# A gather-bound graph kernel: four units instead of three gather raw rows of x, and the source logits of the third and fourth move into the loop's first two turns

## The edit

`RAW` becomes 4. Units 0 and 1 get their source logits ahead of the loop, as before. Units 2 and 3 get them inside the loop's turns 0 and 1: on TensorE after `own_part` of the next unit and ahead of its `fronts`, on ScalarE ahead of `strip_of` of the next unit. In turn 1 the block waits for the copy of unit 0's sums, as it writes into the same PSUM bank. The late blocks use other banks for their transposes, and the small matmul of the test on the edges (`outside`) moves behind the first unit's `mosts`.

```diff
--- before.py
+++ after.py
@@ -102,7 +102,7 @@
     NXG = len(XGROUPS)
     assert XPART % 6 == 0
 
-    RAW = 3
+    RAW = 4
 
     SPREADS = [0, RING, 36, 68, 100, NU]
 
@@ -510,7 +510,11 @@
         raw_space = x_tab[0:D, XPART - 8:XPART, :].rearrange("p b c -> p (b c)")
         raw_t = [raw_space[:, 4 * P * k:4 * P * k + 4 * P] for k in range(2)]
         raw_turned = [bank_t[0:D, 512 * ((k + NXG) % 2):512 * ((k + NXG) % 2) + 4 * P] for k in range(2)]
-        raw_bank = (bank_s, bank_c, bank_h)
+        raw_bank = (bank_s, bank_c, bank_s, bank_s)
+        raw_turned_late = (bank_c[0:D, 0:4 * P], bank_h[0:D, 0:4 * P])
+
+        def raw_turned_of(r):
+            return (raw_turned if r < 6 else raw_turned_late)[r % 2]
 
         hot_b = [t[:, :].bitcast(BF16)[:, 0:UE] for t in hot_t]
 
@@ -1772,7 +1776,7 @@
                     act.wait_ge(x_turned, NXG + r + 1)
                     if r >= 2:
                         act.wait_ge(coef_made, NXG + r - 1)
-                    nc.scalar.activation(raw_t[r % 2], raw_turned[r % 2], ACT.Copy).then_inc(x_copied, 1)
+                    nc.scalar.activation(raw_t[r % 2], raw_turned_of(r), ACT.Copy).then_inc(x_copied, 1)
                 act.wait_ge(coef_made, NXG + 3 * u + 3)
                 nc.scalar.activation(rows_g[:, G * u:G * u + G, D + 1:GW],
                                      raw_bank[u][:, 0:G * H].rearrange("p (j h) -> p j h", h=H), ACT.Copy).then_inc(x_kept, 1)
@@ -1817,8 +1821,9 @@
                 one_hots_turned(p, unit(0))
                 one_hots_turned(p, unit(1))
                 if p == 0:
-                    for u in range(RAW):
-                        raw_coefs(u)
+                    raw_coefs(0)
+                    raw_coefs(1)
+                    act.wait_ge(x_kept, NXG + 2)
                 strip_of(p, unit(0))
                 raise_logits(p, unit(0))
                 for c in units(act, TAIL):
@@ -1826,6 +1831,9 @@
                         keep_sums(p, c.plus(-1))
                     if not c.below(2):
                         row_turn(p, c.plus(-2))
+                    if p == 0 and c.below(RAW - 2):
+                        raw_coefs(c.u + 2)
+                        act.wait_ge(x_kept, NXG + c.u + 3)
                     strip_of(p, c.plus(1))
                     one_hots_turned(p, c.plus(2))
                     if not c.below(2):
@@ -2010,7 +2018,7 @@
                 def turn_raw(r):
                     pe.wait_ge(x_copied, NXG + r - 1)
                     for i in range(4):
-                        turn = nc.tensor.transpose(raw_turned[r % 2][:, P * i:P * i + P], rows_g[:, 4 * r + i, 0:D], ident[:, :])
+                        turn = nc.tensor.transpose(raw_turned_of(r)[:, P * i:P * i + P], rows_g[:, 4 * r + i, 0:D], ident[:, :])
                     turn.then_inc(x_turned, 1)
 
                 pe.wait_ge(first_in[u], 16)
@@ -2032,10 +2040,7 @@
             raw_coefs(1)
             pe.wait_ge(rel_kept, 5)
             pe.wait_ge(base_in, 2)
-            raw_coefs(2)
             pe.wait_ge(x_kept, NXG + 2)
-            pe.wait_ge(outside_ready, 1)
-            nc.tensor.matmul(bank_c[0:1, 0:12], ones[:, 0:1], outside[:, :], start=True, stop=True).then_inc(outside_summed, 1)
 
             def own_part(p, c):
 
@@ -2122,9 +2127,19 @@
                 own_part(p, unit(0))
                 fronts(p, unit(0))
                 mosts(NU * p, unit(0))
+                if p == 0:
+                    pe.wait_ge(outside_ready, 1)
+                    nc.tensor.matmul(bank_c[0:1, 0:12], ones[:, 0:1], outside[:, :], start=True, stop=True)\
+                        .then_inc(outside_summed, 1)
+                    pe.wait_ge(test_step, 26)
                 for c in units(pe, TAIL):
                     n = NU * p + c.u
                     own_part(p, c.plus(1))
+                    if p == 0 and c.below(RAW - 2):
+                        if c.at_least(1):
+                            pe.wait_ge(sums_kept, 1)
+                        raw_coefs(c.u + 2)
+                        pe.wait_ge(x_kept, NXG + c.u + 3)
                     if not c.below(2):
                         extend_row(p, c.plus(-2))
                     fronts(p, c.plus(1))
```

## The program it belongs to

```python
xw = (x @ W).reshape(n, H, D)
a_src = jnp.einsum('nhc,hc->nh', xw, att_src)
a_dst = jnp.einsum('nhc,hc->nh', xw, att_dst)
logits = jax.nn.leaky_relu(a_src[src] + a_dst[dst], NEG_SLOPE)
m = jax.ops.segment_max(logits, dst, num_segments=n)
ex = jnp.exp(logits - m[dst])
s = jax.ops.segment_sum(ex, dst, num_segments=n)
alpha = ex / (s[dst] + EPS)
msg = xw[src] * alpha[..., None]
out = jax.ops.segment_sum(msg, dst, num_segments=n)
return out.mean(axis=1) + bias
# out = _gat(x, ...) + (x @ lW1 + lb1), relu, a second layer like it, residual, layer norm;
# then att = relu([x[src], x[dst]] @ W_lin.T + b_lin), a softmax over each node's edges per channel,
# the weighted sum of [x[src], x[dst]], @ W_out.T + b_out, residual, layer norm
```

## Baseline

| | before |
|---|---|
| time, median of 3 runs | 5976.36 us (5975.43 to 5976.38) |
| the profiled execution's own time | 5976.43 us |
| its span | 5974.6 us |
| GpSimd (POOL) busy | 4437.3 us, 74% |
| TensorE matmul busy | 3912.7 us, 65% |
| VectorE (DVE) busy | 3694.1 us, 62% |
| ScalarE (ACT) busy | 2956.9 us, 49% |
| 4653 gathers (L1076): busy, mean of one | 4393.4 us, 944 ns |

### One profiled run, no edit

The page is one execution under the profiler, slowest core; times in us unless marked ns, Lnnn a source line. Parts: engine busy times, 40 slices in busy tenths (PEclk is TensorE's granted clock), DMA queues, the critical chain, the costliest instruction groups (busy, mean ns, idle before and its releaser), DMA issues. The chain is left out here.

```text
span 5974.6 us, 86432 instructions
## 1 busy us (share of the span) xinstructions
PE 3912.7 (65%) x21983; PEld 3591.3 (60%) x21983; DVE 3694.1 (62%) x9512; ACT 2956.9 (49%) x5694; POOL 4437.3 (74%) x4701
## 2 busy tenths in 40 slices
PE   6655555555555566666666666657777777777776
PEld 5655555555555455555555555547777777777776
DVE  5544444444444555555555555558888888888887
ACT  3333333333333355555555555546666666666665
POOL 6777777777777677777777777767777777777775
PEclk7666666666666566556666565656555555555565
DMA  7323222222323233333333333323333333333332
GB/s 166 70 63 63 63 63 63 63 63 63 63 63 63 55 67 66 66 66 66 66 66 66 66 66 66 66 63 90 90 89 90 89 90 90 89 90 90 89 90 63
DMA packets 329060, 444.76 MB, mean 74 GB/s; under 512 B 138904, under 2 KB 230454, under 8 KB 328400
## 3 DMA queue, kind: packets, MB, share of 16 engines
q0 software_dynamic: 150112, 217.86, 19.0%
q10 hardware_dynamic: 25824, 132.87, 7.2%
q1 hardware_dynamic: 153040, 93.06, 6.1%
HBM read 407.90 MB, written 39.55 MB: 75 GB/s over the span
## 5 line engine op out<-in xcount | busy, mean ns | idle before, releaser
L1076 POOL DMA_INDIRECT rows<-tab,idx_now x4653 | 4393.4, 944 | 1480.6 <-issue 1416.8
L2088 PE MATMUL psum<-share,rows 128*65 128x132 f32 (+10 forms) x6240 | 1178.9, 380 | 0.0
L1328 DVE TENSOR_TENSOR_SCAN psum<-cut,psum 48x224 f32<-48x224 bf16 (+3 forms) x524 | 450.3, 882 | 1087.3 <-PE psum L2059 1071.0
L2088 PEld LDWEIGHTS psum<-share,rows 128*65 128x65 f32 x6240 | 1091.9, 222 | 6.9
L2059 PE MATMUL psum<-ident,strip 128*48 128x128 f32 (+1 forms) x786 | 208.5, 402 | 1060.3 <-ACT strip L1708 1060.1
L2183 PE MATMUL psum<-own,hot_t 112*128 112x64 f32 x3126 | 644.0, 398 | 320.8 <-DVE mix L1549 302.4
L2183 PEld LDWEIGHTS psum<-own,hot_t 112*128 112x128 f32 x3126 | 622.3, 307 | 346.4 <-issue 241.0
L2059 PEld LDWEIGHTS psum<-ident,strip 128*48 128x48 f32 (+1 forms) x786 | 82.9, 133 | 1145.5 <-issue 1132.2
L2199 PE MATMUL psum<-hot,prob 128*128 128x112 f32 x3126 | 668.8, 408 | 11.1 <-DVE prob L1642 11.1
L2199 PEld LDWEIGHTS psum<-hot,prob 128*128 128x128 f32 x3126 | 649.2, 319 | 11.3 <-DVE prob L1642 11.3
L1684 ACT ACTIVATE away<-rel_t,minus_row 112x1536 f32<-112x1536 bf16 (+1 forms) x393 | 611.9, 1557 | 26.8 <-DMA rel_t<-rel_row 20.5
(11 more groups left out here) (246 smaller groups left out, 5531.5 us busy)
## 6 DMA issues: line engine op xcount, KB each, us to landing
rel_t<-rel_row ACTq DMA_DIRECT2D x128, 672.0 KB
rows<-tab,idx_now POOLq DMA_INDIRECT x4653, 2.5
rel_t<-rel_runs ACTq DMA_DIRECT2D x64, 672.0 KB
own<-tab SPq DMA_DIRECT2D x262, 63.0 KB
cut<-cut_row SPq DMA_DIRECT2D x130, 120.2 KB
tab<-row SPq DMA_DIRECT2D x131, 112.0 KB
tab<-row SPq DMA_DIRECT2D x131, 63.0 KB
own<-tab SPq DMA_DIRECT2D x131, 56.0 KB
```

Of the source, the lines that this page charges most:

```text
L1076: nc.gpsimd.indirect_dma_start(rows_of[p][:, G * c.s + j, 0:D] if raw else rows_of[p][:, G * c.s + j, :], None, x if raw else halves[p], b ...
L1328: done = nc.vector.tensor_tensor_scan(running, cuts[:, 0:-1], values, NEG, ALU.add, ALU.max)
L2088: done = nc.tensor.matmul(summed[:, :, LO[j]:HI[j]], rows_g[:, at + j, 0:D + 1], of[:, j, :, 0:SUBS[j]], start=not opened, stop=j == chunk ...
```

## Forecast, written ahead of the run

GpSimd's gathers were taken to bound pass 0, their stream starting after unit 1's sums. One new block (8.1 us), 0.6 for each of two blocks and 1 for the prologue gave about +10 us: 5986 us, range 5979 to 5993.

## Measured

About level: a run takes 0.12% more time than it did.

| | before | after |
|---|---|---|
| time, median of 40 runs each | 5976.37 us (5973.55 to 5980.63) | 5983.93 us (5978.94 to 5987.48) |
| ratio, 95% interval | | 1.0012 (1.0008 to 1.0017) |
| the profiled execution's span | 5974.6 us | 5981.6 us |

The change costs 7.56 us. The page of the changed kernel shows almost nothing of it: GpSimd's busy time is 0.6 us less than before, TensorE's 4.4 us more.

A forecast was written before the change was run, and what follows sets the result against it.

The forecast's parts named there:

- GpSimd's gathers bound pass 0: Pass 0, steady rate: one gather per 1.25 us, other engines have room; the start of the unbroken stream, before at 118.34, counts.
- Filling the first hole: GpSimd, while x's table is stored: twelve raw gathers fill 11.28 us, units 4 and 5 issue 12.8 sooner, second hole lengthens.
- The new block costs 8.14 us: Turn 1, ahead of unit 1's sums: unit 3's raw logits add 8.1 us; unit 2's only move from prologue to turn 0.
- Each block in the loop costs 0.6 us more: Turns 0 and 1: each block holds back strip copies and can't overlap a neighbouring block, estimated 0.6 us each.
- Raw gathers beside the stores: Start-up: raw gathers issued beside the table's stores may delay the prologue by 1 us more.
- Later units keep their distances: After unit 6, which moves from 118.3 to about 128.5 us: later units keep their distances, passes 1 and 2 only shift.
- The strongest other way: Loop blocks much faster or hidden behind waits: chain ends about 108 us, stream 10 us sooner, 5966 us; no separate chance.

## Looking back

### Why the prediction was right in cause and direction, and a quarter too large in size

The main cause: the change puts one more block of raw-logit work (the transposes, copies and matmuls that make one unit's source logits), 7.5 us, ahead of the sums of unit 1, which free the ring's first slot for unit 6, and the unbroken stream of gathers, which sets the time of pass 0, starts when those sums are done. It starts 7.95 us later (126.29 against 118.34 us), and the kernel takes 7.56 us longer. The evidence beyond the two traces, each against the kernel before on the same chip: with the fourth block ahead of the loop instead of inside it the loss was 9.8 us; with the sums done ahead of the block it was 2.9, which is not clear of noise, and 7.0 less than those 9.8; with the logits of units 2 and 3 left out, the kernel was 5.5 us faster than before. From the landing of the last weights to the end of unit 1's sums, traces with two, three and four blocks took 43.0, 49.9 and 57.2 to 58.4 us.

The prediction added up 10.3 us at the start of the stream: 8.14 for the new block, 0.6 each for what both blocks hold back, and 1 for a later prologue. The traces have 7.95: turn 0 of the loop ended 0.1 us sooner than before where 1.6 of loss was counted, turn 1 took 7.1 us more up to the sums where 8.7 was counted, and the sums took 0.96 longer where nothing was counted.

- GpSimd's gathers bound pass 0, and what counts is when the unbroken stream begins: right. Both kernels issue 802 gathers between 500 and 1500 us, and all of the difference is there at unit 6. The Trainium skill, in "DMA: Bandwidth & Descriptors", section "SWDGE vs HWDGE vs iDMA", says that the descriptors of a DMA issued from GpSimd are computed by a program on GpSimd's cores; the trace fits as far as each gather keeps GpSimd busy for 0.94 us, with 0.30 more to the next, in the steady state; what GpSimd does in that time the rows don't show.
- Filling the first hole is worth nothing, since unit 6 waits for the sums of unit 1: right. GpSimd was through with unit 5 at 102.4 us and then stood idle for 23.85. With the late blocks left out, where it could pay, the kernel with the filled hole was 1.45 us below the one without, which is within the scatter of the two (5974.16 to 5982.31 and 5976.73 to 5980.14 us).
- The new block costs 8.14 us: nearly right. The block in turn 1 took 7.5 us from copy to copy (108.96 to 116.45 us), partly at the higher clock: granted 0.69 of 2.4 GHz in that stretch, against 0.50, that is 1.2 GHz, all through the prologue's blocks. But the 24 matmuls of the sums behind it took 4.85 us instead of 3.89, at 0.50 instead of 0.64, which gives 0.96 back. The changed kernel's window over the block:

```profile
108.96:116.45 7.49, 6.87 (x47) 5.94 (x43) 2.69 (x7) 2.20 (x5) 0.00 (x0) 0.69 1.24 106
```

- Each block in the loop costs 0.6 us more by what it holds back, and the prologue starts 1 us later: these terms of the sum were mis-sized. The last weights, with which the prologue's blocks start, came 0.66 us later, and what the block holds back in turn 0 did come later: the transposes of unit 1's logits (TensorE), behind ScalarE's copies of them into a strip, went from 100.30 to 101.74. Yet the scan behind them (VectorE) only went from 102.33 to 102.59, since VectorE does its other work, unit 0's shares and the next one-hots, while TensorE is in the block. VectorE's timeline of the kernel before, then of the changed kernel:

```profile
99.85 1.88 DVE L1393 TENSOR_TENSOR share<-hot,psum 128x400 f32<-128x400 f32 x3
...
101.72 0.62 DVE L1304 TENSOR_TENSOR hot<-rel_all,psum 128x456 f32<-128x456 f32 x1
...
102.33 0.61 DVE L1328 TENSOR_TENSOR_SCAN psum<-cut,psum 48x224 f32<-48x224 bf16 x1
```

```profile
92.57 1.89 DVE L1397 TENSOR_TENSOR share<-hot,psum 128x400 f32<-128x400 f32 x3
94.37 0.16 DVE L1371 CAST parts<-own 112x4 bf16<-112x4 f32 x1
94.44 0.62 DVE L1308 TENSOR_TENSOR hot<-rel_all,psum 128x456 f32<-128x456 f32 x1
...
102.59 0.62 DVE L1332 TENSOR_TENSOR_SCAN psum<-cut,psum 48x224 f32<-48x224 bf16 x1 [7.45 <-PE psum L2064]
```

  In the kernel before the shares and the one-hots stood right ahead of the scan; in the changed kernel they were done 7.5 us ahead of it. The sums of unit 0 then took 4.53 us instead of 4.87, and turn 0 ended level with before, where 1.6 us of loss had been counted. In turn 1 the transposes behind the block's copy came no later behind it (0.8 us) than they came behind the copy of unit 0's sums before (1.0 us), so its 0.6 wasn't there either. The two together are 2.2 us, about the gap between 10.3 and 7.95.
- Raw gathers beside the stores delay the prologue by 1 us: open. In one pair of traces the last weights landed 0.66 us later (68.24 against 67.58 us), well within the scatter of their landing between kernels (67.58 to 74.82). It doesn't carry the loss: with these weights loaded early in both kernels, the changed one was still 4.8 us slower.
- Later units keep their distances: right within 1.1 us; unit 7 starts 7.96 us later, pass 1 6.83, pass 2 7.60.
- The strongest other way, that the blocks run much faster in the loop and the stream starts sooner: it did not happen. Even the quickest block ahead of unit 1's sums, 5.4 us at a granted clock of 1.00 in the changed kernel with its weights loaded early, left its stream 3.9 us behind that of the kernel before with the same early load. For TensorE's clock the Trainium skill, in "TensorE: Matmul & The Clock Gate", Part 1, names two states, 1.2 and 2.4 GHz. The trace agrees in the two levels, 0.50 and 1.00: the changed kernel's was 1.00 from 109 to 111 us and 0.50 from 112 us on, and 0.69 is the mean over the block.

### What to carry to other kernels

A hole in the limiting engine's stream is worth filling only if the next thing that engine waits for isn't already late; find the wait behind the hole, and count what the filler adds ahead of it. In a ring, work for a unit that is needed later should stand behind the sums that free the earliest slot: here the kernel with that order took 7.0 us less than the one with all four blocks ahead of the loop. And see what starts the chain: here it was two loads of weights, issued last, and issuing them some 25 us earlier took 6.1 us off the kernel before, nearly as much as the change had cost.

### What the runs showed of the hardware

- TensorE counted as busy in all of 24.6 us and stayed at half clock: a full busy share did not go with the full clock here. Windows of the kernel before: the three blocks of the prologue, and the sums of units 1 and 2.

```profile
70.30:94.90 24.60, 24.60 (x114) 21.25 (x115) 12.12 (x45) 5.92 (x13) 19.11 (x19) 0.50 0.21 38
...
113.60:117.50 3.90, 3.90 (x29) 3.88 (x29) 2.33 (x9) 0.49 (x3) 0.74 (x1) 0.64 1.25 89
121.90:124.50 2.60, 2.56 (x26) 2.28 (x25) 2.32 (x11) 0.00 (x0) 1.88 (x2) 1.00 1.00 227
```

  The 24 matmuls of a unit's sums took 4.85 us at 0.50, 3.89 at 0.64 and 2.58 at 1.00.
- The landing of the last weights was the loosest point of the start-up. With the loads issued from 59.0 to 62.5 us, they landed between 67.6 and 74.8 us in the six traces that had them there, and the first block of raw logits was done 10.8 to 10.9 us behind them in each.
- GpSimd's pace differed a little from one execution to the next. In four traces (before, changed, four blocks ahead, changed with the early load) a gather from the table kept it busy for a mean of 944 ns and all its work for 4436.7 to 4437.4 us; in the other four for 946 ns and 4443.4 to 4445.1 us. Why isn't shown. These 6 to 8 us are as much as the change is worth, so one trace's end says little here, and its starts say more.
